# Four probability slots in place of two, and the causal mask added by VectorE instead of by a matmul

## What was changed

`prob`, `p_hi` and `p_lo` get four places (two wide, two narrow) in place of two, and the waits for a place go back four slots. The mask matmul of each slot goes; DVE instead adds a float32 mask to the last 128 columns of the scores in PSUM, waits for that, and then takes the maximum. The mask and identity in bfloat16 go, and `x2t`, used at the end, moves into the memory of `w_raw`.

```diff
+    DEEP = 4
+    def row_columns(g):
+        i = g % DEEP // 2
+        a = DEEP // 2 * S + i * (S // 2) if g % 2 else i * S
+        return slice(a, a + (tile_of(g) + 1) * P)
...
-        prob = sb("prob", [P, 2, S], F32)
+        prob = sb("prob", [P, DEEP // 2 * 3 * S // 2], F32)
...
-        x2t = sb("x2t", [P, 2, KD, P], F32)
+        x2t = w_raw[:, 0, 0:2, :].rearrange("p i (k q) -> p i k q", q=P)
...
             def low_probabilities(g):
-                if exists(g - 2):
-                    pool.wait_ge(pt_lo_ready[(g - 2) % 8], 16 * ((g - 2) // 8 + 1))
+                if exists(g - DEEP):
+                    pool.wait_ge(pt_lo_ready[(g - DEEP) % 8], 16 * ((g - DEEP) // 8 + 1))
...
             def scores(g):
-                    last = mm(s_ps[:, b0 + b, 0:w], q_lo[:, hp, tq], k_hi[:, hp, ks], start=False, stop=(b < nb - 1))
+                    last = mm(s_ps[:, b0 + b, 0:w], q_lo[:, hp, tq], k_hi[:, hp, ks], start=False, stop=True)
...
-                mm(s_ps[:, b0 + nb - 1, w - P:w], ident_b[:, :], mask_b[:, :], start=False, stop=True).then_inc(scores_done, 1)
+                last.then_inc(scores_done, 1)
...
             def hi_part(g):
-                if exists(g - 2):
-                    act.wait_ge(pt_hi_ready[(g - 2) % 8], 16 * ((g - 2) // 8 + 1))
+                if exists(g - DEEP):
+                    act.wait_ge(pt_hi_ready[(g - DEEP) % 8], 16 * ((g - DEEP) // 8 + 1))
...
             def exponentials(g):
-                if exists(g - 2):
-                    act.wait_ge(p_lo_ready, g - 1)
+                if exists(g - DEEP):
+                    act.wait_ge(p_lo_ready, g - DEEP + 1)
...
+            def mask_diagonal(g, s_flat, w):
+                dve.wait_ge(scores_done, g + 1)
+                v.tensor_tensor(out=s_flat[:, w - P:w], in0=s_flat[:, w - P:w], in1=mask32[:, :], op=ALU.add).then_inc(masked, 1)
+                dve.wait_ge(masked, g + 1)
...
             def row_max(g):
-                    dve.wait_ge(scores_done, g + 1)
+                    mask_diagonal(g, s_flat, w)
                     v.tensor_reduce(half_max[:, pp, 1:2], s_flat[:, split:w], AX.X, ALU.max).then_inc(max_done, 1)
...
                 else:
-                    dve.wait_ge(scores_done, g + 1)
+                    mask_diagonal(g, s_flat, w)
```

More of the change, by code:

```diff
@@ L13 @@
 F16 = mybir.dt.float16
-BF16 = mybir.dt.bfloat16
 U32 = mybir.dt.uint32
@@ L184, in preln_attention_ffn @@
         v_lo = sb("v_lo", [P, 2, QT, P], F16)
-        prob = sb("prob", [P, 2, S], F32)
-        p_hi = sb("p_hi", [P, 2, S], F16)
-        p_lo = sb("p_lo", [P, 2, S], F16)
+        prob = sb("prob", [P, DEEP // 2 * 3 * S // 2], F32)
+        p_hi = sb("p_hi", [P, DEEP // 2 * 3 * S // 2], F16)
+        p_lo = sb("p_lo", [P, DEEP // 2 * 3 * S // 2], F16)
         ptw_hi = sb("ptw_hi", [P, 2, QT, 2, P], F16)
@@ L194, in preln_attention_ffn @@
         ident32 = sb("ident32", [P, P], F32)
-        ident_b = sb("ident_b", [P, P], BF16)
-        mask_b = sb("mask_b", [P, P], BF16)
+        mask32 = sb("mask32", [P, P], F32)
         ones32 = sb("ones32", [P, P], F32)
@@ L226, in preln_attention_ffn @@
         bias_row = sb("bias_row", [P, D], F32)
-        x2t = sb("x2t", [P, 2, KD, P], F32)
+        x2t = w_raw[:, 0, 0:2, :].rearrange("p i (k q) -> p i k q", q=P)
         xt_hi, xt_lo = xt[:, 0, :, :], xt[:, 1, :, :]
-        xn = prob[:, :, :].rearrange("p a (t d) -> p (a t) d", d=D)
+        xn = prob[:, 0:QT * D].rearrange("p (t d) -> p t d", d=D)
         xn2 = xt[:, :, :, :].rearrange("p a k s -> p (a k s)").bitcast(F32).rearrange("p (t d) -> p t d", d=D)
@@ L264, in ffn_banks @@
             return s_ps[:, i % 2, 0:D], s_ps[:, 2 + i % 2, 0:D]
-        CONSTS = 5
+        CONSTS = 4
         x_loaded = [sem(f"x_loaded{c}") for c in range(NC)]
@@ L303, in preln_attention_ffn @@
         scores_half = sem("scores_half")
+        masked = sem("masked")
         max_done = sem("max_done")
@@ L388, in slot @@
                         sp.wait_ge(pv_done, pv_count(q - 2, narrow))
-                    sp.dma_start_transpose(dst[:, 0:n, :], p_hi[:, par(kh), 0:n * P]).then_inc(pt_hi_ready[kh % 8], 16)
+                    sp.dma_start_transpose(dst[:, 0:n, :], p_hi[:, row_columns(kh)]).then_inc(pt_hi_ready[kh % 8], 16)
                     dst = pt_of(kh, ptw_lo, ptn_lo)
                     sp.wait_ge(p_lo_ready, kh + 1)
-                    sp.dma_start_transpose(dst[:, 0:n, :], p_lo[:, par(kh), 0:n * P]).then_inc(pt_lo_ready[kh % 8], 16)
+                    sp.dma_start_transpose(dst[:, 0:n, :], p_lo[:, row_columns(kh)]).then_inc(pt_lo_ready[kh % 8], 16)
                 if g in (1, 4):
@@ L418, in _ @@
         def _(pool):
-            for m in (ident32, ident_b, mask_b):
+            for m in (ident32, mask32):
                 nc.gpsimd.memset(m[:, :], 0.0).then_inc(consts_zero, 1)
@@ L423, in _ @@
             nc.gpsimd.memset(amax[:, :], 0.0).then_inc(consts_ready, 1)
[L424 to L428, removed]
+            pool.wait_ge(consts_zero, 2)
+            nc.gpsimd.affine_select(out=ident32[:, :], in_=ident32[:, :], compare_op=ALU.not_equal, fill=1.0, base=0,
+                                    pattern=[[-1, P]], channel_multiplier=1).then_inc(consts_ready, 1)
+            nc.gpsimd.affine_select(out=mask32[:, :], in_=mask32[:, :], compare_op=ALU.is_ge, fill=-3e38, base=0,
                                     pattern=[[-1, P]], channel_multiplier=1).then_inc(consts_ready, 1)
@@ L464, in low_probabilities @@
             def low_probabilities(g):
-                w, pp = (tile_of(g) + 1) * P, par(g)
-                if exists(g - 2):
-                    pool.wait_ge(pt_lo_ready[(g - 2) % 8], 16 * ((g - 2) // 8 + 1))
+                at = row_columns(g)
+                if exists(g - DEEP):
+                    pool.wait_ge(pt_lo_ready[(g - DEEP) % 8], 16 * ((g - DEEP) // 8 + 1))
                 pool.wait_ge(p_hi_ready, g + 1)
-                nc.gpsimd.tensor_tensor(out=p_lo[:, pp, 0:w], in0=prob[:, pp, 0:w], in1=p_hi[:, pp, 0:w],
+                nc.gpsimd.tensor_tensor(out=p_lo[:, at], in0=prob[:, at], in1=p_hi[:, at],
                                         op=ALU.subtract).then_inc(p_lo_ready, 1)
@@ L600, in scores @@
                     mm(s_ps[:, b0 + b, 0:w], q_hi[:, hp, tq], k_lo[:, hp, ks], start=False, stop=False)
-                    last = mm(s_ps[:, b0 + b, 0:w], q_lo[:, hp, tq], k_hi[:, hp, ks], start=False, stop=(b < nb - 1))
+                    last = mm(s_ps[:, b0 + b, 0:w], q_lo[:, hp, tq], k_hi[:, hp, ks], start=False, stop=True)
                     if b == 1 and nb > 2:
                         last.then_inc(scores_half, 1)
-                w = cols - (nb - 1) * BANK
-                mm(s_ps[:, b0 + nb - 1, w - P:w], ident_b[:, :], mask_b[:, :], start=False, stop=True).then_inc(scores_done, 1)
+                last.then_inc(scores_done, 1)
             def values(q, narrow, a, b):
@@ L786, in hi_part @@
             def hi_part(g):
-                w, pp = (tile_of(g) + 1) * P, par(g)
+                at = row_columns(g)
                 act.wait_ge(exp_done, g + 1)
-                if exists(g - 2):
-                    act.wait_ge(pt_hi_ready[(g - 2) % 8], 16 * ((g - 2) // 8 + 1))
-                nc.scalar.copy(p_hi[:, pp, 0:w], prob[:, pp, 0:w]).then_inc(p_hi_ready, 1)
+                if exists(g - DEEP):
+                    act.wait_ge(pt_hi_ready[(g - DEEP) % 8], 16 * ((g - DEEP) // 8 + 1))
+                nc.scalar.copy(p_hi[:, at], prob[:, at]).then_inc(p_hi_ready, 1)
             def exponentials(g):
@@ L797, in exponentials @@
                 act.wait_ge(bias_ready, g + 1)
-                if exists(g - 2):
-                    act.wait_ge(p_lo_ready, g - 1)
-                nc.scalar.activation(prob[:, pp, 0:w], s_ps[:, :, :].rearrange("p b n -> p (b n)")[:, b0 * BANK:b0 * BANK + w],
+                if exists(g - DEEP):
+                    act.wait_ge(p_lo_ready, g - DEEP + 1)
+                nc.scalar.activation(prob[:, row_columns(g)], s_ps[:, :, :].rearrange("p b n -> p (b n)")[:, b0 * BANK:b0 * BANK + w],
                                      ACT.Exp, bias=exp_bias[:, pp:pp + 1], scale=c_score[:, h3:h3 + 1],
```

## The program it belongs to

```python
def _L0_attn_ref(x, W_K, W_Q, W_V, W_O):
    k = jnp.einsum('ihd,bpd->biph', W_K, x)
    q = jnp.einsum('ihd,bpd->biph', W_Q, x)
    v = jnp.einsum('ihd,bpd->biph', W_V, x)
    scores = jnp.einsum('biph,biqh->biqp', k, q)
    mask = jnp.tril(jnp.ones((pos, pos), dtype=x.dtype))
    masked = scores * mask - jnp.float32(10000000000.0) * (1.0 - mask)
    attn = jax.nn.softmax(masked / jnp.sqrt(jnp.float32(d_head)), axis=-1)
    z = jnp.einsum('biqp,biph->biqh', attn, v)
    z_flat = jnp.transpose(z, (0, 2, 1, 3)).reshape(b, pos, -1)
    return jnp.einsum('df,bqf->bqd', W_O, z_flat)

x = x + _L0_attn_ref(_layernorm(x), W_K, W_Q, W_V, W_O)
x = x + (jnp.einsum('btd,rde->bte', _layernorm(x), factors) / math.sqrt(rank) + bias)
```

## Baseline

| | |
|---|---|
| median of 3 runs | 1180.8 us (1180.41 to 1181.94) |
| profiled execution's own time | 1183.61 us |
| its span in the profile | 1181.8 us |
| PE busy | 1116.1 us (94%), 8859 matmuls |
| DVE busy | 887.3 us (75%) |
| ACT busy | 763.4 us (65%) |
| POOL busy | 644.8 us (55%) |
| PE busy between 200 and 1000 us | 780.45 us of 800, granted clock 1.00 |
| PE busy between 0 and 100 us | 76.91 us |
| PE busy between 1100 and 1181 us | 64.65 us of 81 |

### Its profile

The page is one execution under the profiler, slowest core; times in us unless marked ns, Lnnn a source line. Parts: engine busy times, 40 slices in busy tenths (PEclk is TensorE's granted clock), DMA queues, the critical chain, the costliest instruction groups (busy, mean ns, idle before and its releaser), DMA issues.

```text
span 1181.8 us, 23864 instructions
## 1 busy us (share of the span) xinstructions
PE 1116.1 (94%) x8859; PEld 777.6 (66%) x8859; DVE 887.3 (75%) x2233; ACT 763.4 (65%) x1113; POOL 644.8 (55%) x375
## 2 busy tenths in 40 slices
PE   5889999999999999999999999999999999999888
PEld 3456657676666767667676766767676666767556
DVE  5677777777687777877786877778787777867767
ACT  2667576676667667576756767676766667666651
POOL 4355575554655555555555555555564556555452
PEclk8989999999999999999999999999999999999989
DMA  3388798797978879788886878788798877787752
GB/s 129 66 155 155 135 174 154 136 156 132 151 129 144 152 131 161 133 155 135 145 145 123 161 130 159 136 148 138 138 155 138 130 135 133 130 136 136 129 107 79
DMA packets 586915, 162.97 MB, mean 138 GB/s; under 512 B 576560, under 2 KB 582832, under 8 KB 586800
## 3 DMA queue, kind: packets, MB, share of 16 engines
q1 hardware_dynamic: 586800, 161.45, 75.8%
HBM read 16.65 MB, written 2.13 MB: 16 GB/s over the span
## 4 chain that ended last, share of the span: by engine, by line
PE 41%; ACT 16%; POOL 14%; DVE 10%; issue 9%; DMA 7%; SPq 2%; ACTq 0%; POOLq 0%; DVEq 0%
POOL p_lo L469 13%; PE m_ps L545 7%; ACT prob L800 6%; ACT p_hi L792 6%; PE s_ps L599 5%; PE s_ps L601 5%; PE s_ps L600 5%; DMA ptw_lo<-p_lo 4%; PE z_ps L629 4%; PE z_ps L630 4%; PE z_ps L631 4%; PE m_ps L536 4%; DVE half_max L967 2%; DMA maxima<-weight_maxima 2%; DVE half_max L965 1%
## 5 line engine op out<-in xcount | busy, mean ns | idle before, releaser
L469 POOL TENSOR_TENSOR p_lo<-prob,p_hi 128x1280 f16<-128x1280 f32 (+15 forms) x256 | 573.9, 2252 | 494.7 <-ACT p_hi L792 356.3
L800 ACT ACTIVATE prob<-s_ps,exp_bias,c_score 128x1280 f32<-128x1280 f32 (+15 forms) x256 | 322.7, 1261 | 220.5 <-POOL p_lo L469 176.9
L792 ACT CAST p_hi<-prob 128x1280 f16<-128x1280 f32 (+15 forms) x256 | 280.3, 1095 | 17.8 <-DMA ptn_hi<-p_hi 12.4
L599 PE MATMUL s_ps<-k_hi,q_hi 128*128 128x512 f16 (+3 forms) x640 | 224.7, 351 | 21.5 <-ACT prob L800 18.9
L600 PE MATMUL s_ps<-k_lo,q_hi 128*128 128x512 f16 (+3 forms) x640 | 224.3, 351 | 0.0
L629 PE MATMUL z_ps<-ptw_hi,v_hi 128*128 128x256 f16 x832 | 223.9, 269 | 0.0
L630 PE MATMUL z_ps<-ptw_lo,v_hi 128*128 128x256 f16 x832 | 223.8, 269 | 0.0
L601 PE MATMUL s_ps<-k_hi,q_lo 128*128 128x512 f16 (+3 forms) x640 | 222.0, 351 | 0.0
L631 PE MATMUL z_ps<-ptw_hi,v_lo 128*128 128x256 f16 x832 | 220.5, 269 | 0.0
L965 DVE TENSOR_REDUCE half_max<-s_ps 128x1 f32<-128x1024 f32 x128 | 156.0, 1219 | 52.3 <-PE s_ps L601 51.9
L536 PE MATMUL m_ps<-xt,w_hi 128*128 128x512 f16 x480 | 123.3, 379 | 1.0
(11 more groups left out here) (119 smaller groups left out, 1927.8 us busy)
## 6 DMA issues: line engine op xcount, KB each, us to landing
w_raw<-in_weights SPq DMA_DIRECT2D x16, 512.0 KB, 4.5
maxima<-weight_maxima SPq DMA_DIRECT2D x15, 256.0 KB, 3.6
acc<-in_L_attn_x SPq DMA_DIRECT2D x4, 512.0 KB, 6.3
f_part<-in_L_ffn_factors SPq DMA_DIRECT2D x8, 256.0 KB, 4.2
ptw_hi<-p_hi SPq DMA_TRANSPOSE x128, 3.9
ptw_lo<-p_lo SPq DMA_TRANSPOSE x128, 4.0
ptn_hi<-p_hi SPq DMA_TRANSPOSE x128, 3.0
ptn_lo<-p_lo SPq DMA_TRANSPOSE x128, 2.8
```

The costliest lines, as they stand in the source:

```text
L469: nc.gpsimd.tensor_tensor(out=p_lo[:, pp, 0:w], in0=prob[:, pp, 0:w], in1=p_hi[:, pp, 0:w], op=ALU.subtract).then_inc(p_lo_ready, 1)
L599: mm(s_ps[:, b0 + b, 0:w], q_hi[:, hp, tq], k_hi[:, hp, ks], start=True, stop=False)
L792: nc.scalar.copy(p_hi[:, pp, 0:w], prob[:, pp, 0:w]).then_inc(p_hi_ready, 1)
L800: nc.scalar.activation(prob[:, pp, 0:w], s_ps[:, :, :].rearrange("p b n -> p (b n)")[:, b0 * BANK:b0 * BANK + w], ACT.Exp, bias=exp_bias[: ...
```

## Forecast, written ahead of the run

The prediction took TensorE (PE) to bound the kernel where the change acts. From 1180.8 us it took 14 for the mask matmuls and 6 for the deeper buffers, added 4 for later VectorE hand-overs: 1165 us, range 1154 to 1177 us.

## Measured

Run time went down by 0.87%.

The changed kernel takes 1171.13 us (median of 4 runs, 1170.69 to 1171.61) against 1181.37 us for the kernel before (4 runs, 1180.41 to 1182.62): a ratio of 0.9913 with a 95% interval of 0.9896 to 0.993. That is 10.2 us faster. The forecast was 1165 us in a range of 1154 to 1177 us.

The account below looks back on a forecast made before the run.

Parts of the forecast that it names:

- TensorE sets the time in the middle of the kernel: Between 200 and 1000 us TensorE is busy for 780.45 of 800 us at the full granted clock, leaving 19.55 us idle.
- nearly one for one: Work taken from TensorE between 200 and 1000 us comes off the kernel's time almost in full.
- the 14 us (256 x 0.055 us) of the forecast: Gain on TensorE from removing one mask matmul in each of 256 slots.
- The four places were counted at 6 us: Gain expected from deeper buffers, through shorter waits of the scores for an exponential on TensorE.
- 11 us as the most that could be gained here: Ceiling over the span on the deeper buffers' gain, from TensorE's 8.2 us of waits for an exponential in 800.
- VectorE's addition was counted at 4 us: Loss on TensorE because VectorE's hand-overs of z_hi and z_lo each come up to 0.35 us later.
- 0.30 us: Estimated duration of VectorE's mask addition on 128 columns, with 0.05 us more for the wait behind it.
- the 975 us of the forecast: VectorE's expected busy time, up from 887 us by 90 us for 256 additions, still under TensorE.
- The sum: Whole-kernel time: 1180.8 - 14 (matmuls) - 6 (places) + 4 (later VectorE hand-overs) = 1165 us.

## Afterwards

### Why the prediction was right in direction and range, and wrong in its terms

The kernel became 10.2 us faster (1181.4 to 1171.1 us), as forecast in direction and within the range of 1154 to 1177 us; the gain forecast was 16 us. The main cause is the four places for the probabilities: with them alone, and the mask still a matmul, the kernel took 1168.9 us, 12.0 us less than the 1180.9 us of the kernel before beside it. The other half of the change, the mask moved from TensorE to VectorE, brought nothing: alone it took 1185.0 us, 4.1 us more. On top of the places it is no gain either (1171.1 against 1168.9 us; the intervals of the two ratios, 0.9896 to 0.993 and 0.9882 to 0.9911, overlap). The forecast had the weights the other way round.

- **TensorE sets the time in the middle of the kernel: right, but not "nearly one for one".** It was busy for 780.45 of 800 us. A run with four places and no mask at all took 1160.8 us, so 256 matmuls fewer were worth 8.1 us and not the 14 us (256 x 0.055 us) of the forecast. The step that failed is taking the count of the instructions as the gain, from 19.55 us of idle time in the profile. Measured by the distances between the starts of matmuls, TensorE lost 28.7 us there to waits (the last section has the working). The distance of 0.06 us between starts is sound. What is saved ahead of a hand-over that another chain sets is lost there: once a head the output product waited for `z_lo` from VectorE, and with TensorE coming earlier the wait in 800 us grew from 15.6 to 18.4 us.
- **The Trainium skill, "TensorE: Matmul & The Clock Gate", section "Wait — 56ns, not 53.3ns?",** gives 55.6 ns for 128 columns back to back at 2.4 GHz. The trace agrees, with 0.06 us from the mask matmul's start to the next one's; by it the sum is again 14 us, which the experiment shows to be the upper bound of the gain and not the gain.
- **The four places were counted at 6 us: right mechanism, half the size.** They brought 12.0 us. ScalarE's waits for GpSimd to be done with a place fell from 176.9 to 30.5 us in the changed kernel, and between 200 and 1000 us TensorE's 8.2 us of waits for an exponential went to nothing. The forecast took 11 us as the most that could be gained here and then struck off nearly half, for lateness from ScalarE's own queue and from VectorE. Both steps missed. The 11 us were scaled up from the 8.2 us; the rows of the whole span have 18.9 us, of which the changed kernel kept 9.0 us, and by the starts of matmuls the 8.2 us were 12.8 us. And in the steady part nothing was left that ScalarE's queue or VectorE would have caused. With the places alone the output product waited longer (23.2 against 15.1 us), which took a part of this back.
- **VectorE's addition was counted at 4 us: right mechanism, less than half the size.** It costs 10.3 us (1171.1 us with it, 1160.8 us without it and without the matmul). Its own duration was well estimated, 0.291 us measured against 0.30 us, and VectorE's 958.3 us busy lie under the 975 us of the forecast mostly because the wait behind the addition does not count as busy. The 74.4 us of additions reach TensorE at a few hand-overs in each head only. Twice a head the weights' product is over just as `z_lo` is written. In the changed kernel the output product at 203.41 us starts 0.11 us after `z_lo` ends (202.88 + 0.42 us), and the profile has it idle for 0.31 us; 24 such waits add 6.1 us in 800 us, and the kernels with the mask as a matmul or with no mask have none there. The true price is higher: with four places and the mask matmul the output product starts 0.52 us after the pair of matmuls ahead of it (201.74 after 201.22 us), and in the changed kernel 0.90 us (203.41 after 202.51 us). At 0.36 to 0.38 us each, 24 of them cost about 9 us, and the long waits of the next point grew by some 2 us. In the same 800 us TensorE is spared 190 mask matmuls of 0.055 us, 10.5 us. The two sides nearly cancel, which is why the move of the mask brought nothing.
- **The long waits behind the maxima were not in the forecast.** Once a head VectorE stood still for 1.3 to 1.9 us until the maxima of the weights came back from DRAM, and the output product of one of the next slots then waited some 1.5 us for `z`: 17.9 us in 800 us in the changed kernel. With that transfer issued one slot (about 4 us) earlier and nothing else changed, VectorE's wait fell from 23.3 to 1.6 us, those waits of TensorE were gone, and the kernel took 1152.5 us, 18.6 us less. The same edit was worth 4.8 us in the kernel before, whose trace had this wait of VectorE too (20.2 us). So the places took one limit away and this transfer became the next, at which part of the gain was given back: with the transfer early in both kernels the change is worth 23.5 us.
- **The sum** was -14 - 6 + 4 = -16 us; the runs give -8.1 - 12.0 + 10.3 = -9.8 us. That this comes near the 10.2 us measured proves nothing, since the three steps lead from the kernel before to the changed one and add up to it by construction. Two terms were too small and one too large, by 6 us each, and the errors partly cancelled: that the time fell within the range is in part luck.

### What to carry to other kernels

When work moves from the engine that sets the time to one that is less busy, look up the hand-overs at which the first waits for the second. The 291 ns on VectorE cost as much as the 55 ns on TensorE gave with four places, and more with two (4.1 us slower), though VectorE was idle for a quarter of the time. Take a duration saved as the upper bound of the gain and follow it to the next wait that another chain ends. Where such a wait stands once per iteration, as this one for a small transfer through DRAM, try moving it, and try it again after each change: one number was worth 4.8 us before the places were there and 18.6 us after, more than either half of this change. A buffer that makes an engine off the critical path wait can still be worth 1%, because that engine frees what the busiest one needs.

### What was not expected of the hardware

TensorE's busy time is not its work. The kernel before and the kernel with four places and the mask matmul run the same 8859 matmuls, yet part 1 of the page has 10.7 us less busy time for the second. (The two profiled executions took 1183.6 and 1167.4 us, so they lie 16.2 us apart and not 12.0 us.)

```profile
PE 1116.1 (94%) x8859; PEld 777.6 (66%) x8859; DVE 887.3 (75%) x2233; ACT 763.4 (65%) x1113; POOL 644.8 (55%) x375
```

```profile
PE 1105.4 (95%) x8859; PEld 778.7 (67%) x8859; DVE 885.4 (76%) x2233; ACT 764.0 (66%) x1113; POOL 644.9 (55%) x375
```

A matmul of 512 columns lasts 0.38 us in the rows (the profile models the ends of matmuls) and the next one starts after 0.22 us, so the first 0.16 us of a wait behind it are hidden under its tail and count as busy. Between 200 and 1000 us, with the granted clock at 1.00, this can be added up: for each matmul the distance to the next start, less the 0.06, 0.11, 0.16 or 0.22 us that 128, 256, 384 or 512 columns take in steady flow, where more than 0.03 us is left.

| kernel | idle in the profile, us of 800 | lost by the starts, us |
|---|---|---|
| before | 19.6 | 28.7 |
| four places, mask matmul | 15.6 | 18.6 |
| changed (four places, mask on VectorE) | 24.0 | 29.9 |
| changed, maxima early | 8.0 | 13.9 |
| four places, mask matmul, maxima early | 3.5 | 5.5 |

The places took 4 us of idle time away in the profile and 10 us by the starts. The Trainium skill says in "Perfetto Trace Analysis", section "Identifying the Most-Contended Engine", that the busy share of matmuls is not a good measure of how close TensorE is to its limit. The trace agrees: 9.1 us of the 28.7 us that the kernel before lost stood in the profile as busy time. Of the 10.7 us over the whole span at most some 3 us can be the clock, whose mean was 0.986 in the one execution and 0.988 in the other.

The clock is one more thing in the profiled runs. Between 150 and 160 us the changed kernel had a mean granted clock of 0.67, after TensorE had waited 4.7 us for `z_lo`, and the kernel before 1.00 (columns: stretch, length, busy of PE, PEld, DVE, ACT and POOL, clock, DMA share, GB/s):

```profile
150.00:160.00 10.00, 5.64 (x24) 3.61 (x25) 7.63 (x24) 6.11 (x9) 5.94 (x4) 0.67 0.89 176
```

```profile
150.00:160.00 10.00, 7.56 (x55) 4.82 (x53) 8.91 (x25) 6.71 (x11) 5.45 (x4) 1.00 0.95 149
```

The levels are 1.2 and 2.4 GHz, so 0.67 means two thirds of the stretch at 1.2 GHz. In the changed kernel with the maxima read back one slot earlier, where that wait was 1.4 us, the clock in this stretch was still 0.83. Whether the long wait brings the fall was not tested.
